# A graph-attention layer on eight cores: single loads for every tile, the last twelve tiles cut after block 5, an epilogue in parts of 3, 3, 1 and 1 blocks

## Chip, cores and metric

The kernel runs on all eight cores of one Trainium2 chip. Each core works on its own 1024 rows and no core waits for another. The metric is the device time of the slowest core in microseconds (us).

## What is computed

The reference is one graph-attention layer over 8192 nodes of 128 features; W, a1, a2, gamma and beta are given.

```python
Wh = h @ W_w.T
si = Wh @ a1
sj = Wh @ a2
e = si[:, None] + sj[None, :]
e = jnp.where(e >= 0, e, NEG_SLOPE * e)
e_masked = jnp.where(adj == 0, FILL_VAL, e)
alpha = jax.nn.softmax(e_masked, axis=1)
agg = alpha @ Wh
elu = jnp.where(agg > 0, agg, jnp.expm1(agg))
return _layer_norm(h + elu, gamma, beta)
```

The kernel sums weighted rows of h first and multiplies by W afterwards, since `alpha @ (h @ W.T)` is `(alpha @ h) @ W.T`.

## The kernel before

A core holds its 1024 rows as eight **blocks** of 128 and goes over the 8192 columns in 64 **tiles** of 128 nodes. A tile is a 128 x 1024 piece of the transposed adjacency matrix (int32, 512 KB), loaded into one of 20 buffers of `adj_sb`. For each tile VectorE makes the weights with one operation (`weights`, L638), and TensorE multiplies them with the scaled rows of x, one **product** per block (L322; in the profile a product is two matmul records), adding up in PSUM (`acc`, 129 columns a block: 128 sums and the softmax's denominator). The rows of x come in 16 loads of 258 KB. VectorE takes scores from them (L586) and ScalarE scales them (L493). The tiles go in four stages of 16; between stages ScalarE rescales `acc` (L487).

All loads are issued by SyncE (SP) on one queue in the order that `loads_of` lists. Tiles 0 to 15 are loaded one by one (`load_one`, L256), tiles 16 to 51 in pairs of 1 MB with one semaphore a pair (`load_adj`, L262), and a pair waits until VectorE has used both buffers. Tiles 52 to 63, the last twelve, are loaded in two pieces each: all twelve **early pieces** (columns of blocks 0 to 4, 320 KB each, SPANS[0]), then all twelve **late pieces** (blocks 5 to 7, 192 KB, SPANS[1]). The small load `tail` (W transposed, gamma and beta, 65 KB) is issued after tile 0's.

The work on each engine stands in a list written out by hand. TensorE's end is:

```python
for t in range(NT - ENDS, NT - BY_BLOCK):
    end_tile(t, 0)
pe.wait_ge(end_ready, ENDS)
for b in range(3):
    end_block(b)
```

So it takes the early pieces of tiles 52 to 57 tile by tile, and then waits until VectorE has made the weights of all twelve early pieces (`end_ready` at 12). From there it goes block by block through tiles 58 to 63, so that blocks get finished one after the other; the late pieces follow in the same way.

The **epilogue** runs in four parts of blocks, PARTS. For a part k, ScalarE copies the sums out of PSUM (`take_sums`, L500), TensorE transposes them (`turn`, L376), ScalarE copies the transposes (`take_turned`, L507), TensorE multiplies by W (`project`, L388), ScalarE makes exp and relu with the reciprocal denominator as the scale (`exponential` L515, `positive` L521). VectorE makes that reciprocal (`invert`, L667 and L670), joins exp, relu and h (`add_exponential` L676, `add_positive` L685), takes mean and variance (`statistics` L693, `moments` L699, `variance` L704), subtracts the mean (`centre` L710) and, after GpSimd's power of -1/2 (`deviation`, L788), multiplies and adds beta (`scale`, L720). SP stores a part when its blocks are scaled (L281). Each engine runs its own list in order, so an instruction that waits holds up all behind it.

`widen_rows` (L335) spreads gamma and beta over the partitions with two matmuls; TensorE does it ahead of tile 2. `warm` (L310) is matmuls on zeros in the opening, where TensorE has nothing else.

Of the kernel before, what the change touches and what calls it, by code (L numbers as in the profile page):

```python
# [32 lines left out]
SPANS = [(0, 5), (5, OWN)]  # L33
AHEAD = 4
FIRST_PAIR = 16
# [10 lines left out]
def loads_of():  # L46

    order = [f"x{n}" for n in range(FIRST_GROUPS)] + ["a0", "tail"]
    for t in range(1, FIRST_PAIR):
        if t - 1 in X_AT:  # L50
            order.append(f"x{X_AT[t - 1]}")
        order.append(f"a{t}")
    for t in range(FIRST_PAIR, NT - ENDS, 2):
        for before in (t - 1, t):
            if before in X_AT:
                order.append(f"x{X_AT[before]}")
        order.append(f"a{t}")
    for c in range(len(SPANS)):
        order += [f"{'bc'[c]}{t}" for t in range(NT - ENDS, NT)]
    return order  # L60


def pieces_of():

    pieces, first = {}, 0
    for load in loads_of():
# [4 lines left out]
        count = 2 if load[0] == "a" and t >= FIRST_PAIR else 1  # L71
        pieces[load] = (first, t, count, c0 * P, c1 * P)
        first += P * count * (c1 - c0) * P
# [3 lines left out]
PARTS = [(0, 3), (3, 5), (5, 7), (7, 8)]  # L77
# [12 lines left out]
def gat_kernel(nc, x_flat, adj_flat, a_and_w, w_t_and_rows, out):  # L90

    ctx = ExitStack()
    with ctx:  # L93
# [65 lines left out]
        adj_loaded = [sem(f"adj_loaded{k}") for k in range(BUFS // 2)]  # L159
        one_loaded = [sem(f'one_loaded{k}') for k in range(FIRST_PAIR)]  # L160
# [81 lines left out]
        def _(sp):  # L242
# [8 lines left out]
            def piece(load):  # L251
                first, t, count, c0, c1 = pieces[load]
                return adj_flat[first:first + P * count * (c1 - c0)].rearrange("(p c) -> p c", p=P)

            def load_one(t):
                sp.dma_start(adj_sb[:, t, :], piece(f"a{t}")).then_inc(one_loaded[t], 16)  # L256

            def load_adj(t):
                if t >= BUFS:

                    sp.wait_ge(e_ready, t + 1 - BUFS + 1)
                sp.dma_start(adj_sb[:, t % BUFS:t % BUFS + 2, :].rearrange("p a r -> p (a r)"),  # L262
                             piece(f"a{t}")).then_inc(
                    adj_loaded[t % BUFS // 2], 16)
# [19 lines left out]
            for load in loads_of():  # L284
# [6 lines left out]
                elif int(load[1:]) < FIRST_PAIR:  # L291
                    load_one(int(load[1:]))
# [8 lines left out]
        def _(pe):  # L301
# [29 lines left out]
            def widen_rows():  # L331

                pe.wait_ge(tail_loaded, 16)
                for n in range(2):
# [70 lines left out]
            warm(5)  # L405
            clear()
            for t in range(NT - ENDS):
                if t - 1 in MAX_AT:
                    column_max(MAX_AT[t - 1])
                if t == 2:  # L410
                    widen_rows()
# [13 lines left out]
            end_block(4, 2, BY_BLOCK)  # L425
            for t in range(NT - ENDS, NT - BY_BLOCK):
                end_tile(t, 1)
                if t == NT - ENDS:
                    turn(1)
                if t == NT - ENDS + 1:  # L430
                    project(1)
            pe.wait_ge(end_ready, 2 * ENDS)
            end_block(5)
# [3 lines left out]
            end_block(7, 3, BY_BLOCK)  # L437
            turn(3)
            project(2)
# [3 lines left out]
        def _(act):  # L443
# [109 lines left out]
            take_sums(1)  # L553
            exponential(0)
            positive(0)
            take_turned(1)
# [4 lines left out]
            take_sums(3)  # L561
            take_turned(3)
            for k in (2, 3):
                exponential(k)
                positive(k)

        @block.vector
        def _(dve):
# [74 lines left out]
            def tile(t):  # L643
# [7 lines left out]
                if t < FIRST_PAIR:  # L651
                    dve.wait_ge(one_loaded[t], 16)
                else:
                    dve.wait_ge(adj_loaded[t % BUFS // 2], 16 * ((t - FIRST_PAIR) // BUFS + 1))
# [80 lines left out]
            dve.wait_ge(one_loaded[0], 16)  # L735
# [109 lines left out]
```

## Time and profile before

| | us |
|---|---|
| median of 3 runs (147.1 to 147.38) | 147.3 |
| the profiled execution | 146.83 |
| its span on the slowest core (core 5) | 145.0 |
| spans of the other cores | 144.1 to 144.7 |
| TensorE busy (share of the span) | 131.0 (90%) |
| VectorE busy | 115.2 (79%) |
| ScalarE busy | 42.8 (30%) |
| loads: 38.44 MB, their packets' share of 16 DMA engines | 81.5% |

The profile tells of one execution, on its slowest core. The span is the time from the core's first to its last instruction, 1.8 us less than that execution's own time. "Busy" for TensorE counts pipelined matmuls, so it says little of how full the array is; the count of records in a stretch says more. The chain of waits is the work that ended last, followed back from the end, step by step, to what released it. Times in the rows are from the span's start.

### The profile page before, as it was taken

What the parts mean: (1) busy time and instruction counts of PE and PEld (TensorE: products, weight loads), DVE (VectorE), ACT (ScalarE), POOL (GpSimd) and SP (SyncE); (2) the same over time, 40 slices, a digit from 0 to 9 for tenths busy, and PEclk for the clock granted to TensorE, in tenths of its full rate; (3) what the DMA queues carried; (4) which work ended last, traced back from release to release, by engine and by line L of the source; (5) the groups of instructions that cost most, each with busy time, mean ns of one, the idle gap of its engine ahead of it and who ended that gap; (6) DMA issues with size and microseconds to landing.
All of it is one profiled execution on the core that took longest, in us unless ns stands there. A gap on an engine that the chain in (4) does not pass through costs nothing.

```text
span 145.0 us, 2947 instructions; the slowest of 8 cores (144.1 to 145.0 us)
## 1 busy us (share of the span) xinstructions
PE 131.0 (90%) x1108; PEld 125.2 (86%) x1108; DVE 115.2 (79%) x304; ACT 42.8 (30%) x141; POOL 4.1 (3%) x12
## 2 busy tenths in 40 slices
PE   4859999999998999999999999999999999989700
PEld 2536899999997999989999999999999999979600
DVE  0498999879849669689998697999998789288193
ACT  3117920000359300000669000025590001460520
POOL 3000000000000000000000000000000000022021
PEclk9999999999999999999999999999999999999965
DMA  4899999999999999999999999999999981002101
GB/s 108 184 301 327 336 328 339 311 366 329 355 335 318 299 310 334 349 321 342 336 346 345 310 349 335 348 339 305 291 358 291 338 271 57 0 0 57 38 0 54
DMA packets 12046, 38.63 MB, mean 266 GB/s; under 512 B 1280, under 2 KB 4096, under 8 KB 9728
## 3 DMA queue, kind: packets, MB, share of 16 engines
q1 hardware_dynamic: 12032, 38.44, 81.5%
q8 instruction: 9, 0.15, 0.4%
q14 instruction: 5, 0.04, 0.1%
HBM read 37.91 MB, written 0.52 MB: 265 GB/s over the span
## 4 chain that ended last, share of the span: by engine, by line
PE 49%; DMA 31%; SPq 8%; DVE 5%; issue 3%; ACT 2%; POOL 1%; POOLq 0%; DVEq 0%
PE acc L322 47%; DMA adj_sb<-adj_flat 31%; SPq L256 4%; SPq L246 3%; DVE wgt L638 2%; ACT work L515 1%; PE p_two L388 1%; ACT agg L521 1%; DVE junk L586 1%; POOL rstd L788 1%; PE p_two L376 0%; POOLq L93 0%; PE p_one L388 0%; SPq L274 0%; DVE agg L685 0%
## 5 line engine op out<-in xcount | busy, mean ns | idle before, releaser
L322 PE MATMUL acc<-x_sb,wgt 128*128 128x129 f32 x896 | 103.4, 276 | 0.7 <-ACT acc L487 0.4
L322 PEld LDWEIGHTS acc<-x_sb,wgt 128*128 128x128 f32 x896 | 101.3, 192 | 2.1 <-DVE wgt L638 1.8
L638 DVE SCALAR_TENSOR_TENSOR wgt<-p_one,g_cols,adj_sb 128x1024 f32<-128x1024 f32 (+2 forms) x44 | 41.3, 987 | 8.5 <-DMA adj_sb<-adj_flat 8.4
L638 DVE SCALAR_TENSOR_TENSOR wgt<-p_two,g_cols,adj_sb 128x1024 f32<-128x1024 f32 (+1 forms) x33 | 40.5, 1247 | 5.2 <-DMA adj_sb<-adj_flat 4.7
L493 ACT ACTIVATE x_sb<-x_sb,q_cols 128x128 f32<-128x128 f32 x56 | 17.2, 417 | 0.1
L459 ACT ACTIVATE g_cols<-gap 128x16 f32<-128x16 f32 x4 | 0.8, 211 | 51.5 <-DVE gap L607 51.5
L322 PEld LDWEIGHTS acc<-own_scaled,wgt 128*128 128x128 f32 x128 | 14.5, 192 | 0.9 <-ACT own_scaled L493 0.5
L322 PE MATMUL acc<-own_scaled,wgt 128*128 128x129 f32 x128 | 15.0, 276 | 0.3 <-DVE wgt L638 0.2
L586 DVE CUSTOM_DVE_ANT_0 junk<-x_sb,work 128x128 f32<-128x128 f32 x64 | 14.5, 284 | 0.0
L487 ACT ACTIVATE acc<-acc,shrink 128x129 f32<-128x129 f32 x24 | 6.4, 357 | 4.7 <-PE acc L322 4.7
L310 PE MATMUL acc<-zeros 128*128 128x387 bf16 x24 | 6.1, 393 | 1.9 <-POOL zeros L796 1.9
L500 ACT COPY sums<-acc 128x258 f32<-128x258 f32 (+2 forms) x4 | 1.5, 374 | 20.0 <-PE acc L322 20.0
L788 POOL TENSOR_TENSOR rstd<-var_eps,minus_half 128x2 f32<-128x2 f32 (+2 forms) x4 | 3.0, 738 | 137.8 <-DVE var_eps L704 137.8
L574 DVE CUSTOM_DVE_ANT_0 junk<-x_sb,work 128x128 f32<-128x128 f32 x8 | 1.8, 287 | 5.7 <-ACT work L525 5.7
L676 DVE SCALAR_TENSOR_TENSOR work<-work,x_sb 128x256 f32<-128x256 f32 (+2 forms) x4 | 1.7, 422 | 5.4 <-ACT work L515 5.4
L310 PEld LDWEIGHTS acc<-zeros 128*128 128x128 bf16 x24 | 2.7, 115 | 3.6 <-POOL zeros L796 1.9
L586 DVE DVE_READ_ACCUMULATOR2_ANT s_cols<- 128x1 f32 x64 | 5.2, 81 | 0.0
L452 ACT ACTIVATE p_two<-agg 128x512 f32<-128x512 f32 x4 | 2.4, 596 | 5.6 <-DVE agg L621 5.6
L452 ACT ACTIVATE p_one<-agg 128x512 f32<-128x512 f32 x4 | 2.4, 601 | 4.9 <-DVE agg L621 4.9
L621 DVE TENSOR_SCALAR agg<-si_sb,top 128x512 f32<-128x512 f32 x7 | 3.4, 479 | 0.0
L317 PEld LDWEIGHTS p_one<-ident,si_cols 128*128 128x128 f32 x16 | 1.9, 189 | 1.5 <-DVE si_cols L574 1.5
L720 DVE SCALAR_TENSOR_TENSOR work<-work,rstd,wide_sb 128x128 f32<-128x128 f32 x8 | 2.4, 346 | 0.9 <-POOL rstd L788 0.8
(58 smaller groups left out, 48.4 us busy)
## 6 DMA issues: line engine op xcount, KB each, us to landing
adj_sb<-adj_flat SPq DMA_DIRECT2D x18, 1024.0 KB, 27.0
adj_sb<-adj_flat SPq DMA_DIRECT2D x16, 512.0 KB, 14.5
x_sb<-x_flat SPq DMA_DIRECT2D x16, 258.0 KB, 16.6
adj_sb<-adj_flat SPq DMA_DIRECT2D x12, 320.0 KB, 21.1
adj_sb<-adj_flat SPq DMA_DIRECT2D x12, 192.0 KB, 11.5
out<-work SPq DMA_DIRECT2D x2, 128.0 KB, 1.9
out<-work SPq DMA_DIRECT2D x1, 192.0 KB, 3.5
aw_sb<-a_and_w SPq DMA_DIRECT2D x1, 65.0 KB, 1.9
```

The lines of the kernel that those rows point to most:

```text
L246: sp.dma_start(x_sb[:, first:first + count, :].rearrange("p b k -> p (b k)"), rows).then_inc(x_loaded[n], 16)
L256: sp.dma_start(adj_sb[:, t, :], piece(f"a{t}")).then_inc(one_loaded[t], 16)
L310: nc.tensor.matmul(acc[:, n % BANKS, 0:3 * DB], zeros[:, 0:P], zeros[:, :], start=True, stop=True, skip_group_check=True)
L322: return nc.tensor.matmul(acc_of(b), wgt[:, t % SLOTS, b * P:(b + 1) * P], table_of(t), start=False, stop=t == NT - 1, skip_group_check=True)
L452: nc.scalar.activation((p_two, p_one)[s % 2][:, halves(h)], rise[:, halves(h)], ACT.Exp, scale=SLOPE - 1.0).then_inc(p_ready, 1)
L487: nc.scalar.activation(acc_of(b), acc_of(b), ACT.Copy, scale=shrink[:, s, b:b + 1]).then_inc(rescaled, 1)
L493: nc.scalar.activation(table_of(t)[:, 0:D], x_sb[:, t, 0:D], ACT.Copy, scale=q_cols[:, t:t + 1]).then_inc(scaled, 1)
L586: ins = nc.vector.tensor_tensor_reduce(junk[:, n % 2, k, :], x_sb[:, t, 0:D], v2_row, 1.0, 0.0, ALU.mult, ALU.add, s_cols[:, t:t + 1])
L621: nc.vector.tensor_scalar(rise[:, halves(h)], si, top_of(s), 0.0, ALU.add, ALU.max).then_inc(rise_ready, 1)
L638: return nc.vector.scalar_tensor_tensor(out=wgt[:, t % SLOTS, part], in0=(p_two, p_one)[s % 2][:, part], scalar=g_cols[:, t:t + 1], in1=ad ...
L720: nc.vector.scalar_tensor_tensor(out=work[:, b, :], in0=work[:, b, :], scalar=rstd[:, b:b + 1], in1=beta_sb[:, :], op0=ALU.mult, op1=ALU.a ...
L788: nc.gpsimd.tensor_tensor(rstd[:, b0:b1], var_eps[:, b0:b1], minus_half[:, b0:b1], ALU.pow).then_inc(rstd_ready, 1)
```

## The change

Tiles 16 to 51 are loaded one by one like the first sixteen, each with a semaphore of its buffer. `tail` is issued ahead of tile 0's load. `widen_rows` moves into TensorE's opening, in place of three warming matmuls. The last twelve tiles are cut after block 5: early pieces of six blocks (384 KB), late pieces of two (128 KB). The epilogue's parts become blocks 0 to 2, 3 to 5, 6, and 7, and the lists of TensorE, ScalarE and VectorE are rewritten for them.

```diff
-SPANS = [(0, 5), (5, OWN)]
+SPANS = [(0, 6), (6, OWN)]
 AHEAD = 4
-FIRST_PAIR = 16
...
-    order = [f"x{n}" for n in range(FIRST_GROUPS)] + ["a0", "tail"]
-    for t in range(1, FIRST_PAIR):
+    order = [f"x{n}" for n in range(FIRST_GROUPS)] + ["tail", "a0"]
+    for t in range(1, NT - ENDS):
         if t - 1 in X_AT:
             order.append(f"x{X_AT[t - 1]}")
-        order.append(f"a{t}")
-    for t in range(FIRST_PAIR, NT - ENDS, 2):
-        for before in (t - 1, t):
-            if before in X_AT:
-                order.append(f"x{X_AT[before]}")
         order.append(f"a{t}")
...
-PARTS = [(0, 3), (3, 5), (5, 7), (7, 8)]
+PARTS = [(0, 3), (3, 6), (6, 7), (7, 8)]
...
             def load_adj(t):
                 if t >= BUFS:
 
-                    sp.wait_ge(e_ready, t + 1 - BUFS + 1)
-                sp.dma_start(adj_sb[:, t % BUFS:t % BUFS + 2, :].rearrange("p a r -> p (a r)"),
-                             piece(f"a{t}")).then_inc(
-                    adj_loaded[t % BUFS // 2], 16)
+                    sp.wait_ge(e_ready, t - BUFS + 1)
+                sp.dma_start(adj_sb[:, t % BUFS, :], piece(f"a{t}")).then_inc(adj_loaded[t % BUFS], 16)
...
             def widen_rows():
 
                 pe.wait_ge(tail_loaded, 16)
+                pe.wait_ge(si_kept, 1)
...
             spread(1)
-            warm(5)
+            widen_rows()
+            warm(2)
             clear()
             for t in range(NT - ENDS):
                 if t - 1 in MAX_AT:
                     column_max(MAX_AT[t - 1])
-                if t == 2:
-                    widen_rows()
                 tile(t)
...
             end_block(4, 2, BY_BLOCK)
+            end_block(5)
             for t in range(NT - ENDS, NT - BY_BLOCK):
                 end_tile(t, 1)
-                if t == NT - ENDS:
+                if t == NT - ENDS + 1:
                     turn(1)
-                if t == NT - ENDS + 1:
+                if t == NT - ENDS + 4:
                     project(1)
             pe.wait_ge(end_ready, 2 * ENDS)
-            end_block(5)
             end_block(6)
             end_block(7, 0, 3)
             turn(2)
             end_block(7, 3, BY_BLOCK)
+            project(2)
             turn(3)
-            project(2)
             project(3)
...
             take_sums(0)
             take_turned(0)
-            take_sums(1)
             exponential(0)
             positive(0)
+            take_sums(1)
             take_turned(1)
             exponential(1)
             positive(1)
             take_sums(2)
             take_turned(2)
             take_sums(3)
+            exponential(2)
+            positive(2)
             take_turned(3)
-            for k in (2, 3):
-                exponential(k)
-                positive(k)
+            exponential(3)
+            positive(3)
...
-            invert(0)
-            for k in range(len(PARTS)):
+            def total(k):
                 add_exponential(k)
-                if k in (1, 3):
-                    scale(k - 1)
                 add_positive(k)
-                if k in (0, 2):
-                    invert(k + 1)
                 statistics(k)
                 moments(k)
                 variance(k)
-                centre(k)
-                if k == 1:
-                    scale(1)
-                    invert(2)
-            scale(len(PARTS) - 1)
+
+            invert(0)
+            total(0)
+            invert(1)
+            centre(0)
+            add_exponential(1)
+            scale(0)
+            add_positive(1)
+            statistics(1)
+            moments(1)
+            variance(1)
+            centre(1)
+            scale(1)
+            invert(2)
+            invert(3)
+            total(2)
+            total(3)
+            centre(2)
+            centre(3)
+            scale(2)
+            scale(3)
```

Three places show how the instructions move. First SP's list of loads and stores from the last full tiles on, before (line numbers are those of each kernel; 128x2048 is a pair of tiles, 128x640 and 128x384 the early and late pieces):

```order
L246 DMA x_sb<-x_flat 128x516
L262 DMA adj_sb<-adj_flat 128x2048 [waits e_ready] x5
L271 DMA adj_sb<-adj_flat 128x640 [waits e_ready] x12
L271 DMA adj_sb<-adj_flat 128x384 x12
L281 DMA out<-work 128x3x128 [waits out_ready]
L281 DMA out<-work 128x2x128 [waits out_ready] x2
L281 DMA out<-work 128x128 [waits out_ready]
```

and in the change:

```order
L238 DMA x_sb<-x_flat 128x516
L251 DMA adj_sb<-adj_flat 128x1024 [waits e_ready] x9
L258 DMA adj_sb<-adj_flat 128x768 [waits e_ready] x12
L258 DMA adj_sb<-adj_flat 128x256 x12
L268 DMA out<-work 128x3x128 [waits out_ready] x2
L268 DMA out<-work 128x128 [waits out_ready] x2
```

The pairs become single tiles, and 64 KB of each of the twelve last tiles move from the late to the early piece.

Second, TensorE's end, from the first projection on (L322 is the products, L376 the transposes, L388 the projections), before:

```order
L388 MATMUL p_two<-wgb_sb,num_t 128x128 x3
L322 MATMUL acc<-x_sb,wgt 128x129 x7
L376 MATMUL p_two<-ident,sums 128x128 x2
L322 MATMUL acc<-x_sb,wgt 128x129 x3
L388 MATMUL p_two<-wgb_sb,num_t 128x128 x2
L322 MATMUL acc<-x_sb,wgt 128x129 x27
L376 MATMUL p_one<-ident,sums 128x128 x2
L322 MATMUL acc<-x_sb,wgt 128x129 x3
L376 MATMUL p_two<-ident,sums 128x128
L388 MATMUL p_one<-wgb_sb,num_t 128x128 x2
L388 MATMUL p_two<-wgb_sb,num_t 128x128
```

and in the change, where the same three are L307, L362 and L374:

```order
L374 MATMUL p_two<-wgb_sb,num_t 128x128 x3
L307 MATMUL acc<-x_sb,wgt 128x129 x14
L362 MATMUL p_two<-ident,sums 128x128 x3
L307 MATMUL acc<-x_sb,wgt 128x129 x6
L374 MATMUL p_two<-wgb_sb,num_t 128x128 x3
L307 MATMUL acc<-x_sb,wgt 128x129 x11
L362 MATMUL p_one<-ident,sums 128x128
L307 MATMUL acc<-x_sb,wgt 128x129 x3
L374 MATMUL p_one<-wgb_sb,num_t 128x128
L362 MATMUL p_two<-ident,sums 128x128
L374 MATMUL p_two<-wgb_sb,num_t 128x128
```

Between the transposes and the projection of part 1 there are now six products instead of three, and behind that projection 14 instead of 30.

Third, VectorE's epilogue from part 1's `add_positive` to the first work on part 2, before:

```order
L685 SCALAR_TENSOR_TENSOR agg<-agg,work 128x256 [waits exp_added,pos_ready]
L693 BN_STATS stats<-agg 128x6 [waits y_ready]
L693 BN_STATS stats<-agg 128x6
L699 BN_AGGR mean_var<-stats 128x2 [waits stats_ready] x2
L704 TENSOR_SCALAR var_eps<-mean_var 128x2 [waits mean_ready]
L710 SCALAR_TENSOR_TENSOR work<-agg,mean_var,wide_sb 128x128 x2
L720 SCALAR_TENSOR_TENSOR work<-work,rstd,wide_sb 128x128 [waits centred,rstd_ready]
L720 SCALAR_TENSOR_TENSOR work<-work,rstd,wide_sb 128x128 [waits centred]
L667 TENSOR_SCALAR den<-sums 128x2 [waits sums_taken]
L670 RECIPROCAL rden<-den 128x2 [waits den_ready]
L676 SCALAR_TENSOR_TENSOR work<-work,x_sb 128x256 [waits exp_ready]
```

and in the change:

```order
L668 SCALAR_TENSOR_TENSOR agg<-agg,work 128x384 [waits exp_added,pos_ready]
L676 BN_STATS stats<-agg 128x6 [waits y_ready]
L676 BN_STATS stats<-agg 128x6 x2
L682 BN_AGGR mean_var<-stats 128x2 [waits stats_ready] x3
L687 TENSOR_SCALAR var_eps<-mean_var 128x3 [waits mean_ready]
L693 SCALAR_TENSOR_TENSOR work<-agg,mean_var,wide_sb 128x128 x3
L703 SCALAR_TENSOR_TENSOR work<-work,rstd,wide_sb 128x128 [waits centred,rstd_ready]
L703 SCALAR_TENSOR_TENSOR work<-work,rstd,wide_sb 128x128 [waits centred] x2
L650 TENSOR_SCALAR den<-sums 128x1 [waits sums_taken]
L653 RECIPROCAL rden<-den 128x1 [waits den_ready]
L650 TENSOR_SCALAR den<-sums 128x1 [waits sums_taken]
L653 RECIPROCAL rden<-den 128x1 [waits den_ready]
```

Part 1 has three blocks instead of two there, and the reciprocals of parts 2 and 3 stand behind part 1's `scale` (L703).

## Rows read from the trace of the kernel before

**Rows 1.** Windows of core 5, columns in the first line.

```profile
core 5: us, PE busy (x) PEld busy (x) DVE busy (x) ACT busy (x) POOL busy (x), PEclk, DMA share, GB/s
20.00:40.00 20.00, 20.00 (x182) 20.00 (x181) 18.07 (x44) 1.70 (x6) 0.00 (x0) 1.00 1.01 339
40.00:70.00 30.00, 29.31 (x251) 28.19 (x250) 23.52 (x52) 7.91 (x28) 0.00 (x0) 1.00 1.00 326
70.00:100.00 30.00, 30.00 (x269) 29.86 (x268) 26.57 (x62) 9.81 (x34) 0.00 (x0) 1.00 0.99 337
100.00:116.00 16.00, 16.00 (x144) 15.86 (x143) 14.50 (x17) 6.64 (x25) 0.00 (x0) 1.00 1.00 315
...
134.00:138.40 4.40, 2.84 (x22) 2.37 (x21) 1.34 (x6) 2.42 (x8) 0.00 (x0) 1.00 0.11 32
138.50:145.00 6.50, 0.00 (x0) 0.00 (x0) 3.73 (x18) 0.62 (x2) 1.31 (x2) 0.50 0.11 30
```

**Rows 2.** Timeline, TensorE of core 5: start, us, instruction, idle before and releaser.

```profile
4.18 1.06 PE L396 MATMUL p_two<-aw_sb 128*128 128x128 f32 x4
...
17.98 0.61 PE L335 MATMUL p_one<-ident,wgb_sb 128*128 128x128 f32 x4
...
44.23 0.60 PE L322 MATMUL acc<-x_sb,wgt 128*128 128x129 f32 x3 [0.40 <-ACT acc L487]
```

**Rows 3.** Timeline, VectorE of core 5, the last twelve tiles.

```profile
114.19 4.21 DVE L638 SCALAR_TENSOR_TENSOR wgt<-p_one,g_cols,adj_sb 128x640 f32<-128x640 f32 x6 [0.17 <-DMA adj_sb<-adj_flat]
119.01 4.82 DVE L638 SCALAR_TENSOR_TENSOR wgt<-p_one,g_cols,adj_sb 128x384 f32<-128x384 f32 x9 [0.61 <-DMA adj_sb<-adj_flat]
```

**Rows 4.** The same timeline on core 4.

```profile
114.76 7.54 DVE L638 SCALAR_TENSOR_TENSOR wgt<-p_one,g_cols,adj_sb 128x640 f32<-128x640 f32 x13 [0.18 <-DMA adj_sb<-adj_flat]
```

**Rows 5.** Groups of instructions of core 5 by form: busy us, mean ns.

```profile
L638 DVE SCALAR_TENSOR_TENSOR wgt<-p_one,g_cols,adj_sb 128x1024 f32<-128x1024 f32 x20 | 24.9, 1278 | 6.4 <-DMA adj_sb<-adj_flat 6.4
L638 DVE SCALAR_TENSOR_TENSOR wgt<-p_one,g_cols,adj_sb 128x640 f32<-128x640 f32 x12 | 10.1, 881 | 1.5 <-DMA adj_sb<-adj_flat 1.4
```

**Rows 6.** Timeline, TensorE of core 0, start of the block-by-block part.

```profile
117.53 5.18 PE L322 MATMUL acc<-x_sb,wgt 128*128 128x129 f32 x44 [0.38 <-DVE wgt L638]
122.54 0.49 PE L376 MATMUL p_two<-ident,sums 128*128 128x128 f32 x3
```

**Rows 7.** Timeline, TensorE of core 5, part 0's transposes and part 1's projection.

```profile
122.79 0.49 PE L376 MATMUL p_two<-ident,sums 128*128 128x128 f32 x3
...
126.49 0.83 PE L322 MATMUL acc<-x_sb,wgt 128*128 128x129 f32 x6
...
128.03 0.71 PE L388 MATMUL p_two<-wgb_sb,num_t 128*128 128x128 f32 x4 [0.70 <-ACT num_t L507]
```

**Rows 8.** The chain of waits of core 5, the last products.

```profile
135.00 0.69 PE acc L322 x6
```

**Rows 9.** Timeline of core 5, epilogue of part 0 (three blocks).

```profile
126.05 0.89 ACT L515 ACTIVATE work<-p_two,rden 128x128 f32<-128x128 f32 x3
...
126.97 0.56 DVE L676 SCALAR_TENSOR_TENSOR work<-work,x_sb 128x384 f32<-128x384 f32 x1 [2.85 <-ACT work L515]
...
127.74 0.56 DVE L685 SCALAR_TENSOR_TENSOR agg<-agg,work 128x384 f32<-128x384 f32 x1 [0.21 <-ACT agg L521]
...
130.61 0.87 DVE L720 SCALAR_TENSOR_TENSOR work<-work,rstd,wide_sb 128x128 f32<-128x128 f32 x3
```

**Rows 10.** Timeline of core 5, epilogue of part 3 (one block).

```profile
136.39 0.27 ACT L507 COPY num_t<-p_two 128x128 f32<-128x128 f32 x1 [0.42 <-PE p_two L376]
136.71 0.49 PE L388 MATMUL p_two<-wgb_sb,num_t 128*128 128x128 f32 x2
...
138.82 0.37 ACT L515 ACTIVATE work<-p_two,rden 128x128 f32<-128x128 f32 x1 [0.84 <-DVE rden L670]
...
140.91 0.28 DVE L685 SCALAR_TENSOR_TENSOR agg<-agg,work 128x128 f32<-128x128 f32 x1
...
142.62 0.35 DVE L720 SCALAR_TENSOR_TENSOR work<-work,rstd,wide_sb 128x128 f32<-128x128 f32 x1 [0.44 <-POOL rstd L788]
```

More of the change, by code:

```diff
@@ L70, in pieces_of @@
         c0, c1 = (0, OWN) if load[0] == "a" else SPANS["bc".index(load[0])]
-        count = 2 if load[0] == "a" and t >= FIRST_PAIR else 1
-        pieces[load] = (first, t, count, c0 * P, c1 * P)
-        first += P * count * (c1 - c0) * P
+        pieces[load] = (first, t, c0 * P, c1 * P)
+        first += P * (c1 - c0) * P
     return pieces
-PARTS = [(0, 3), (3, 5), (5, 7), (7, 8)]
+PARTS = [(0, 3), (3, 6), (6, 7), (7, 8)]
 def stage_of(t):
@@ L158, in gat_kernel @@
         rows_ready = sem("rows_ready")
-        adj_loaded = [sem(f"adj_loaded{k}") for k in range(BUFS // 2)]
-        one_loaded = [sem(f'one_loaded{k}') for k in range(FIRST_PAIR)]
+        adj_loaded = [sem(f"adj_loaded{k}") for k in range(BUFS)]
         early_loaded = [sem(f'early_loaded{k}') for k in range(ENDS)]
@@ L251, in piece @@
             def piece(load):
[L252 to L256, printed above, removed]
+                first, t, c0, c1 = pieces[load]
+                return adj_flat[first:first + P * (c1 - c0)].rearrange("(p c) -> p c", p=P)
             def load_adj(t):
                 if t >= BUFS:
-                    sp.wait_ge(e_ready, t + 1 - BUFS + 1)
-                sp.dma_start(adj_sb[:, t % BUFS:t % BUFS + 2, :].rearrange("p a r -> p (a r)"),
-                             piece(f"a{t}")).then_inc(
-                    adj_loaded[t % BUFS // 2], 16)
+                    sp.wait_ge(e_ready, t - BUFS + 1)
+                sp.dma_start(adj_sb[:, t % BUFS, :], piece(f"a{t}")).then_inc(adj_loaded[t % BUFS], 16)
             def load_end(t, c):
@@ L290, in _ @@
                     load_end(int(load[1:]), "bc".index(load[0]))
-                elif int(load[1:]) < FIRST_PAIR:
-                    load_one(int(load[1:]))
                 else:
@@ L650, in tile @@
                     dve.wait_ge(p_ready, 2 * (s + 1))
[L651 to L654, printed above, removed]
+                dve.wait_ge(adj_loaded[t % BUFS], 16 * (t // BUFS + 1))
                 weights(t, slice(0, ROWS)).then_inc(e_ready, 1)
@@ L734, in _ @@
             dve.wait_ge(g_ready, 1)
-            dve.wait_ge(one_loaded[0], 16)
+            dve.wait_ge(adj_loaded[0], 16)
             for h in range(2):
@@ L840 @@
         adj_t = rows.reshape(ROWS, NT, P).transpose(2, 1, 0)
-        adj_flat = np.concatenate([adj_t[:, t:t + n, c0:c1].reshape(-1) for _, t, n, c0, c1 in pieces_of().values()])
+        adj_flat = np.concatenate([adj_t[:, t, c0:c1].reshape(-1) for _, t, c0, c1 in pieces_of().values()])
         maps.append({"x_flat": x_flat, "adj_flat": adj_flat, **shared})
```

## The prediction, made before the changed kernel had run

> **What bounds the kernel now.** I read the windows first. TensorE's records come at a steady pace: 269 in the 30 us from 70 to 100, one every 0.1115 us, so a product is 0.223 us. In the 30 us before there are only 251 [rows 1]. The DMA share is 1.00 or close to it from 20 to 116 us, while the rate is 315 to 339 GB/s [rows 1]. So two things run side by side at nearly the same speed: a DMA stream that never rests, and TensorE, which works on what has landed. Whatever TensorE gains it keeps only as long as it does not catch up with the loads.
>
> Next the timeline. TensorE's stalls are short: 0.40 us at 44.23, for example [rows 2]. The one place where it must have a whole set of loads is the end of the early pieces. On core 5 the block-by-block part began without a wait: on core 0 it took 5.01 us from its first record to part 0's transposes (44 records, 0.114 us each) [rows 6], and on core 5 those transposes stand at 122.79 [rows 7], so it began at 117.78. On core 0 it did wait, 0.38 us, for VectorE's last early weights [rows 6]. So this margin is about zero already.
>
> Last, the chain of waits: the products end at 135.00 + 0.69 = 135.69 [rows 8], and the last `scale` at 142.97 [rows 10]. The tail behind the products is 7.28 us, ScalarE and VectorE in turn.
>
> **The change, part by part** (core 5, this one execution: 146.83 us with a span of 145.0; the median is 0.47 us above it, and I add the difference to the median).
>
> *Single loads.* The 18 records missing from 40 to 70 [rows 1] are 18 x 0.1115 = 2.0 us of stalls, and they stand where pairs are consumed: both halves of a pair land together, so the first comes half a pair late. With single loads it comes some 1.5 us earlier (512 KB at 326 to 339 GB/s), more than the longest stall. I take -2.0 us on TensorE; at worst 0. SP gets 18 more issues, but the single loads up to 38 us were kept up with at a DMA share of 1.01 [rows 1], so nothing for these. The rate itself I leave as it is: 339 GB/s where the moves are mostly single tiles, 326 and 337 where they are pairs [rows 1]. The Trainium skill ("DMA: Bandwidth & Descriptors", section "Bandwidth") advises batching a DMA to 1 MiB or more for most of the peak rate, which speaks against this edit; the windows here show no gain from the larger loads.
>
> *Opening.* `widen_rows` leaves the stream of products: four records at 17.98 [rows 2], 4 x 0.1115 = -0.45 us. In the opening it replaces three warming matmuls, work on zeros with no consumer, so it costs nothing there; if `tail` came late it would delay the first product, but it now goes ahead of tile 0's load on the queue, which itself moves by one 65 KB load and is needed only once the scores are through. Nothing for that.
>
> *The cut after block 5.* TensorE now takes six products instead of five from tiles 52 to 57: 12 more records, +1.37 us. So it reaches the wait for the early weights at 117.78 - 2.0 - 0.45 + 1.37 = 116.7. What it waits for comes later. The early pieces are now 12 x 384 = 4608 KB. In the old order that many bytes of the last twelve tiles are 12 x 320 + 4 x 192 KB, so the last early piece lands when the fourth late piece did. VectorE's group of six at 114.19 is three early and three late ones, and the nine from 119.01 begin, after a wait for the DMA, with the fourth [rows 3]. So: 119.0 on core 5. On core 4 VectorE had no such wait, and 13 operations from 114.76 put the fourth late one near 117.2 [rows 4]; that is the other end among the cores. Behind it comes one operation of 768 columns: between 0.881 us for 640 and 1.278 for 1024 [rows 5], 1.01 by interpolation, and a hand-over that I take as under 0.1. The block-by-block part begins at 120.1 on core 5 and 118.4 on core 4. **TensorE stands still for about 3.4 us on core 5 and 1.7 on core 4.** Everything gained before is used up there, and the start is +2.3 us on core 5.
>
> *After that point.* 60 products remain instead of 66: -1.37 us. Part 1's projection no longer stalls: before, six records from 126.49 were through at 127.17, the projection began at 128.03 [rows 7], and it was picked up slowly, -0.95 in all; now six products, 1.3 us, lie between transposes and projection instead of three, and the wait was 0.70 [rows 7]. Its third block adds three records, +0.34, part 2 loses one, -0.11. Sum for the end of the products: +2.3 - 1.37 - 0.95 + 0.23 = **+0.2 us**.
>
> *The tail.* Parts 2 and 3 are now one block each, which looks like a gain, but VectorE gets to them late. Part 1's projection ends 3.25 us ahead of the last product (28 records and a transpose). Call that T. VectorE's `add_exponential` is at T + 0.92 and takes 0.56, part 0's `scale` is now queued behind it, 0.87, `add_positive` starts at T + 2.35 and 2.7 us later `scale` of part 1 (2.87 in [rows 9], less the two small operations of a reciprocal that stood between), 0.87 long: T + 5.9. Only then come the reciprocals that part 2's exp waits for: exp at T + 6.35. From there by [rows 10]: exp, relu and the copy of part 3's transposes, each some 0.27 behind the other, to T + 7.2; projection 0.5; exp and relu 0.65; `add_positive` to the end of the last `scale` 2.06. That is T + 10.4, or 7.15 us behind the last product, against 7.28. I take 0; it is -2.5 if the reciprocals were ready when the products end.
>
> *The clock.* While products run the granted clock is 1.00 of 2.4 GHz. After them, with TensorE busy for 2.84 of 4.40 us and then no more, it is 0.50 [rows 1], 1.2 GHz. Stalls up to the 0.40 us above did not lower it; one of 2 to 3.4 us does not occur in the trace. At the start, matmuls of the products' kind ran four in 1.06 us, 0.265 each [rows 2], 0.15 more than 0.114. No row tells how long a low stretch lasts once work resumes. The nearest from below are these four, 1.06 us at the slow pace in the opening, 0.6 us lost; from above the 6.5 us at the end, 24 records instead of 57, 3.7 us lost. TensorE is at full work again right after the standstill, as it was in the opening and never again at the end, so I take a value nearer to the lower: **+1.4**; 0 if the clock does not fall, and 2.5 for the range's upper end. The Trainium skill ("TensorE: Matmul & The Clock Gate", section "Why this matters for your kernels") warns that an idle gap between bursts of matmuls brings the low clock back; the end of this trace agrees, and no gap inside it is long enough to test it.
>
> The latest of eight cores need not be also the one that loses most by the clock, and core 5 was the latest here: -0.4. Sum: +0.2 + 0 + 1.4 - 0.4 = +1.2 us, 147.3 + 1.2 = **148.5 us**.
>
> **The rivals.**
> 1. *Standstill without a fall of the clock.* All else as above: +0.2 - 0.4 = -0.2, 147.1 us, no change that can be measured. For it: every gap seen so far kept the clock. Against it: at the end TensorE's last records are those at 136.71 [rows 10] and the clock is low from 138.5 on [rows 1].
> 2. *Faster: the early pieces land sooner.* The price is the DMA pace from 100 to 116 us. That window moved 315 GB/s; at the 337 of the window before [rows 1] its 16 us would be 1.0 us shorter, the wait on most cores would shrink to 1 us or so, too short to touch the clock, and the end comes 1.2 us earlier: 146.1. It decides where the last early piece lands before about 118 on the latest core. The larger packets of 3072 bytes a row speak for it, the full DMA share against.
> 3. *Single loads are slower.* By the skill's rule above the loads would come late everywhere. If the rate from 38 to 118 us were 315, the lowest of the windows, instead of 330 [rows 1], the last early piece comes 3.8 us later: 151 or more. The 339 GB/s of single tiles speak against it.
>
> **Chances.** Forecast 0.45, rival 1 0.22, rival 2 0.28, rival 3 0.05. A difference under 0.2%, 0.3 us, cannot be told from no change. Slower: forecast, rival 3 and a little of rival 1, 0.53. Same: most of rival 1, 0.17. Faster: rival 2 and the rest, 0.30. The range leaves out rival 3 and the faster half of rival 2: from 146.4 to 149.6, the upper end with a clock loss of 2.5 us. The forecast's own range is 147.9 to 149.6.
>
> **What would show it.** In the new profile: a wait of TensorE for VectorE's weights of 768 columns, 1.5 to 3.5 us long, near 117 to 120 us on every core; a granted clock of 0.50 on some cores right behind it, with records 0.265 us apart; no missing records from 40 to 70; VectorE's reciprocals of part 2 some 2.5 us behind the last product, and ScalarE idle until then. I am wrong if TensorE passes the early pieces with less than 1 us of wait, or if the clock stays at 1.00 through it.

## The result, and the profile after

The changed kernel takes 150.44 us (median of 6 runs, 148.81 to 151.57) against 147.34 for the kernel before in the same session: a ratio of 1.0169, 95% interval 1.0133 to 1.0205. Ratios here and below leave out executions in the slow state (here the one of 151.57 us), so they are not the quotients of the medians. The kernel is slower, as forecast, but by 3.1 us between the medians, or 2.5 by the ratio, instead of 1.2, and outside the range (146.4 to 149.6). The profiled execution, 148.81 us, was the fastest of the six, so its trace shows less than the usual loss; its spans are 145.9 to 146.9 us.

The windows of its slowest core, core 6 (columns as in [rows 1]):

```profile
20.00:40.00 20.00, 20.00 (x181) 20.00 (x181) 18.05 (x44) 1.70 (x6) 0.00 (x0) 1.00 1.00 333
40.00:70.00 30.00, 30.00 (x268) 29.85 (x268) 26.22 (x58) 9.63 (x34) 0.00 (x0) 1.00 0.99 325
70.00:100.00 30.00, 30.00 (x269) 29.85 (x268) 25.90 (x57) 9.10 (x33) 0.00 (x0) 1.00 1.00 325
100.00:116.00 16.00, 16.00 (x144) 15.85 (x143) 12.78 (x13) 5.66 (x20) 0.00 (x0) 1.00 1.00 326
117.30:120.10 2.80, 0.20 (x2) 0.01 (x1) 2.55 (x4) 0.00 (x0) 0.00 (x0) 0.91 0.96 314
120.20:123.00 2.80, 2.80 (x13) 2.80 (x14) 2.67 (x7) 0.00 (x0) 0.00 (x0) 0.50 0.23 74
123.20:126.00 2.80, 2.80 (x28) 2.80 (x27) 1.85 (x5) 0.15 (x1) 0.00 (x0) 1.00 0.01 3
```

Four things answer to [rows 1]. The stalls from 40 to 70 are mostly gone: 268 records here, 262 to 269 over the cores, where there were 251 to 259. From 70 to 100 the DMA share is as high as before, but the engines move 325 GB/s instead of 337. At 117.3 TensorE has nothing to do. And behind that its clock is 0.50, half of 2.4 GHz: 13 records in 2.8 us, one every 0.215 us, where the next window has 28.

The timeline of TensorE on core 6, the standstill (it answers to [rows 6]):

```profile
115.33 2.17 PE L307 MATMUL acc<-x_sb,wgt 128*128 128x129 f32 x18
120.18 5.07 PE L307 MATMUL acc<-x_sb,wgt 128*128 128x129 f32 x31 [2.68 <-DVE wgt L624]
```

The row names VectorE's weights. VectorE's timeline on that core shows whom VectorE waits for (it answers to [rows 3]):

```profile
112.59 3.89 DVE L624 SCALAR_TENSOR_TENSOR wgt<-p_one,g_cols,adj_sb 128x768 f32<-128x768 f32 x4 [0.56 <-DMA adj_sb<-adj_flat]
116.89 1.02 DVE L624 SCALAR_TENSOR_TENSOR wgt<-p_one,g_cols,adj_sb 128x768 f32<-128x768 f32 x1 [0.41 <-DMA adj_sb<-adj_flat]
118.15 6.11 DVE L624 SCALAR_TENSOR_TENSOR wgt<-p_one,g_cols,adj_sb 128x768 f32<-128x768 f32 x12 [0.25 <-DMA adj_sb<-adj_flat]
```

VectorE is short of pieces too, so the load is the cause. The chain of waits says the same: a DMA of 16.89 us up to 118.15, two operations of weights, then the products.

```profile
101.17 16.89 DMA adj_sb<-adj_flat
118.15 0.91 DVE wgt L624
119.11 1.03 DVE wgt L624
120.18 6.52 PE acc L307 x44
```

Every core shows this; TensorE is idle for 1.97 to 3.26 us (the bracket of the timeline, 2.68 here). The clock fell on four cores (0, 3, 4, 6). From the start of the block part to the end of the products those four took 17.11 to 17.41 us; the four whose clock stayed took 15.77, core 5 from 120.72 to 136.50. So a fall costs 1.3 to 1.6 us.

The tail, from the timeline of core 6 (it answers to [rows 10]):

```profile
136.46 0.83 PE L307 MATMUL acc<-x_sb,wgt 128*128 128x129 f32 x6
...
138.96 0.88 DVE L703 SCALAR_TENSOR_TENSOR work<-work,rstd,wide_sb 128x128 f32<-128x128 f32 x3 [0.23 <-POOL rstd L782]
139.76 0.15 DVE L650 TENSOR_SCALAR den<-sums 128x1 f32<-128x1 f32 x1
139.94 0.16 DVE L653 RECIPROCAL rden<-den 128x1 f32<-128x1 f32 x1
...
140.19 0.37 ACT L500 ACTIVATE work<-p_one,rden 128x128 f32<-128x128 f32 x1 [2.60 <-DVE rden L653]
...
144.12 0.62 DVE L703 SCALAR_TENSOR_TENSOR work<-work,rstd,wide_sb 128x128 f32<-128x128 f32 x2
```

The products end at 136.46 + 0.83 = 137.29. ScalarE is idle for 2.60 us until the reciprocal of part 2, which is queued behind part 1's `scale`. The tail is 7.45 us there (7.25 to 7.45 over the cores); worked out in the same way it is 7.30 or 7.31 on every core before.

### The profile page after: what moved, and what is told of

Read it like the earlier page. It is cut to its first block, busy times and chain, and to the rows that moved or that the text cites. A ratio compares the mean times of both kernels' runs of the same rounds, so it can differ in the third digit from the quotient of the medians.

```text
span 146.9 us, 2960 instructions; the slowest of 8 cores (145.9 to 146.9 us)
## 1 busy us (share of the span) xinstructions
PE 131.9 (90%) x1105; PEld 126.4 (86%) x1105; DVE 116.6 (79%) x304; ACT 43.0 (29%) x141; POOL 4.0 (3%) x12
## 4 chain that ended last, share of the span: by engine, by line
DMA 61%; DVE 11%; SPq 11%; PE 9%; issue 3%; POOL 1%; ACT 1%; POOLq 0%; DVEq 0%; ACTq 0%
DMA adj_sb<-adj_flat 61%; PE acc L307 8%; SPq L251 7%; DVE wgt L624 7%; SPq L238 3%; DVE work L703 1%; POOL rstd L782 1%; PE p_two L374 1%; ACT work L500 1%; DVE stats L676 1%; DVE agg L607 1%; DVE agg L668 1%; PE p_two L362 0%; POOLq L86 0%; SPq L258 0%
## 5 line engine op out<-in xcount | busy, mean ns | idle before, releaser
L307 PE MATMUL acc<-x_sb,wgt 128*128 128x129 f32 x896 | 103.9, 277 | 2.7 <-DVE wgt L624 2.7
L307 PEld LDWEIGHTS acc<-x_sb,wgt 128*128 128x128 f32 x896 | 102.5, 194 | 3.3 <-DVE wgt L624 2.9
L624 DVE SCALAR_TENSOR_TENSOR wgt<-p_one,g_cols,adj_sb 128x1024 f32<-128x1024 f32 (+2 forms) x44 | 42.3, 990 | 7.7 <-DMA adj_sb<-adj_flat 7.4
L624 DVE SCALAR_TENSOR_TENSOR wgt<-p_two,g_cols,adj_sb 128x1024 f32<-128x1024 f32 (+1 forms) x33 | 41.0, 1247 | 6.1 <-DMA adj_sb<-adj_flat 5.6
L307 PEld LDWEIGHTS acc<-own_scaled,wgt 128*128 128x128 f32 x128 | 14.5, 192 | 1.1 <-DVE wgt L624 0.6
L307 PE MATMUL acc<-own_scaled,wgt 128*128 128x129 f32 x128 | 15.0, 277 | 0.4 <-DVE wgt L624 0.4
L485 ACT COPY sums<-acc 128x387 f32<-128x387 f32 (+1 forms) x4 | 1.5, 375 | 20.3 <-PE acc L307 20.1
L782 POOL TENSOR_TENSOR rstd<-var_eps,minus_half 128x3 f32<-128x3 f32 (+1 forms) x4 | 2.9, 726 | 139.6 <-DVE var_eps L687 139.6
L659 DVE SCALAR_TENSOR_TENSOR work<-work,x_sb 128x384 f32<-128x384 f32 (+1 forms) x4 | 1.7, 426 | 5.2 <-ACT work L500 5.2
L374 PE MATMUL p_two<-wgb_sb,num_t 128*128 128x128 f32 x14 | 2.5, 307 | 3.0 <-ACT num_t L492 3.0
L374 PEld LDWEIGHTS p_two<-wgb_sb,num_t 128*128 128x128 f32 x14 | 2.0, 208 | 3.2 <-ACT num_t L492 3.2
```

The source lines that it names most:

```text
L307: return nc.tensor.matmul(acc_of(b), wgt[:, t % SLOTS, b * P:(b + 1) * P], table_of(t), start=False, stop=t == NT - 1, skip_group_check=True)
L374: mm = nc.tensor.matmul(blocks_of(k, proj_ps[k])[:, b - b0, :], num_t[:, b, :], wt_sb[:, :], start=True, stop=True)
L624: return nc.vector.scalar_tensor_tensor(out=wgt[:, t % SLOTS, part], in0=(p_two, p_one)[s % 2][:, part], scalar=g_cols[:, t:t + 1], in1=ad ...
L782: nc.gpsimd.tensor_tensor(rstd[:, b0:b1], var_eps[:, b0:b1], minus_half[:, b0:b1], ALU.pow).then_inc(rstd_ready, 1)
```

## The experiments

The twelve runs are in three sets of four, each on one chip; times differ between chips (the kernel before takes 149.4, 147.6 and 149.4 us), so I compare ratios, and times within a set. A load counts as landed when the last of its sixteen DMA engines has signalled. Theory 1: the fall of the clock behind the standstill costs the slowest core 1.5 us or more. Theory 4: single loads move fewer bytes per us from 70 us on, so that the last early piece lands late. The rivals were that the cut alone makes it late, that the low clock costs nothing, and that the tail decides.

### First set: the parts of the change

**fill**: the change, with twelve matmuls of zeros in the standstill, into a PSUM bank that nobody uses then.

```diff
+            fill(12)
             pe.wait_ge(end_ready, ENDS)
```

> The changed kernel with twelve matmuls on zeros (about 2 us) put into TensorE's list between the early pieces of tile 57 and the wait for all twelve early pieces. Theory 1 (the standstill lowers the clock, and that is part of the loss): the wait for VectorE still ends at 119 to 121 us, but the granted clock stays at 1.00 behind it on all cores; the slowest core gains 1.5 to 2.5 us on the changed kernel, 147.5 to 148.5 us, ratio to before 1.001 to 1.008. Theory 2 (only the later start counts, the low clock costs nothing that is on the path): no difference to the changed kernel, 149.8 us, ratio 1.017.

**singles**: the kernel before with single loads and the new opening; old cut, old epilogue.

```diff
-    for t in range(FIRST_PAIR, NT - ENDS, 2):
...
-            warm(5)
+            widen_rows()
+            warm(2)
...
-                if t == 2:
-                    widen_rows()
```

> The kernel before with the single loads, tail's load ahead of tile 0's and widen_rows in the opening; cut and epilogue as before. Theory 1 (what TensorE gains is lost in a standstill behind the early pieces): TensorE is at the wait near 115.3 us instead of 117.8, waits 1.5 to 2.5 us, goes on near 117.5, and on some cores the clock falls: 147.3 to 149 us, middle 148. Theory 3 (the gain of the single loads stays and only the cut costs time): 145 to 146.5 us. Theory 4 (single loads slow the whole stream): the last early piece lands 0.9 us or more later than before, near 117, and the time is 149 or more.

**cut**: the other half, namely the new cut and epilogue on the kernel before, with its pairs and its opening.

```diff
-SPANS = [(0, 5), (5, OWN)]
+SPANS = [(0, 6), (6, OWN)]
...
-PARTS = [(0, 3), (3, 5), (5, 7), (7, 8)]
+PARTS = [(0, 3), (3, 6), (6, 7), (7, 8)]
```

> The changed kernel with the pairs of tiles, the old place of tail and of widen_rows put back; that leaves the cut after block 5 and the epilogue in parts of 3, 3, 1 and 1. Theory 1: TensorE reaches the wait near 119.1 us, the last early piece lands near 118.5, so it waits 0.5 to 1.5 us, too short for the clock to fall; the end is 0.2 to 0.9 us later than before, 147.5 to 148.3 us. Theory 3 (the cut and the epilogue are the whole loss): 149.5 us or more, with the clock low or the tail longer than the 7.5 us of before.

**invert**: the change, with the reciprocals of parts 2 and 3 ahead of part 1's last two steps.

```diff
             variance(1)
+            invert(2)
+            invert(3)
             centre(1)
             scale(1)
-            invert(2)
-            invert(3)
```

> The changed kernel with the reciprocals of parts 2 and 3 moved ahead of part 1's centre and scale in VectorE's list. Theory 1 (the tail's length is set by VectorE's order): part 2's exp starts about 1.9 us sooner behind the last product, the tail gets 0.9 us shorter (6.7 instead of 7.6 us), so 148.9 us where the changed kernel has 149.8. Rival (the tail is bound by ScalarE and the two projections): unchanged, 149.8.

| | us | ratio, 95% interval | last early piece lands, mean of cores | cores whose clock fell behind the wait |
|---|---|---|---|---|
| fill | 152.22 | 1.0183, 1.0131 to 1.0235 | 121.8 | 1 |
| singles | 151.61 | 1.0140, 1.0085 to 1.0196 | 119.0 (320 KB pieces) | 4 |
| cut | 149.54 | 1.0002, 0.9977 to 1.0027 | 120.5 | 1 |
| invert | 152.70 | 1.0199, 1.0134 to 1.0264 | 121.9 | 6 |

The cut and the new epilogue alone cost nothing that can be measured. The single loads with the new opening cost 1.4% alone, as theory 4 had it, although TensorE there waits for pieces of the old, smaller size; on its slowest core, by TensorE's timeline:

```profile
113.77 5.53 PE L307 MATMUL acc<-x_sb,wgt 128*128 128x129 f32 x48
121.79 2.63 PE L307 MATMUL acc<-x_sb,wgt 128*128 128x129 f32 x12 [2.50 <-DVE wgt L623]
```

With the same cut, the last early piece lands 1.3 us later with single loads (fill and invert) than with pairs (cut). The fill kept the clock on 7 of 8 cores, and yet its ratio is the 1.017 that was expected if the low clock cost nothing. But there was no run of the unaltered change on that chip (on another it took 1.0265, below), and the ratio is not told apart from invert's: inconclusive on the price of the fall, so I repeated it below. The reciprocals did what they were to do: in the timeline of invert's core 7 exp of part 2 now waits 0.71 us, and the tail is 6.45 us.

```profile
143.16 0.37 ACT L500 ACTIVATE work<-p_one,rden 128x128 f32<-128x128 f32 x1 [0.71 <-DVE rden L653]
...
147.98 0.62 DVE L703 SCALAR_TENSOR_TENSOR work<-work,rstd,wide_sb 128x128 f32<-128x128 f32 x2
```

That is 1.0 us off the tail, against a loss of 3 us: the tail is not where the time went.

### Second set: size and place

**before2** and **after2**: the two kernels again, side by side.

> The kernel before again, for a trace from the same chip as the runs beside it. All theories: no wait of TensorE over 1 us at the end of the early pieces, clock at 1.00 until the products end; its landings are the measure for the single loads beside it.

> The changed kernel again, on the same chip as the runs beside it. Theory 1 (standstill and low clock): a wait of 2.2 us or more on every core, the clock at 0.50 behind it on half of the cores or more, ratio 1.015 to 1.03. Theory 4 (single loads move fewer bytes in the same time): from 70 to 100 us 2 to 4% less GB/s than before2 at the same DMA share, and the last bytes of the last twelve tiles land 1 to 1.5 us later.

**halves**: the change, each full tile as two loads of 64 partitions.

```diff
-                sp.dma_start(adj_sb[:, t % BUFS, :], piece(f"a{t}")).then_inc(adj_loaded[t % BUFS], 16)
+                whole = piece(f"a{t}")
+                for h in range(2):
+                    rows = slice(h * P // 2, (h + 1) * P // 2)
+                    sp.dma_start(adj_sb[rows, t % BUFS, :], whole[rows, :]).then_inc(adj_loaded[t % BUFS], 16)
```

> The changed kernel with each full tile loaded by two DMAs of 64 partitions, 256 KB each: the same packets, twice the DMAs. Theory 4a (each DMA costs the stream a fixed time, some 70 ns, which is what 18 more of them cost the change): 52 more DMAs put the last early piece another 3 to 4 us later than in after2. Theory 4b (the smaller packets cost it, 4096 instead of 8192 bytes, not the number of DMAs): the landings are those of after2 to within 0.7 us.

**four**: the single loads and the opening kept; the last twelve tiles cut after block 4, so that an early piece is 256 KB and less has to be complete before TensorE goes block by block. The epilogue's parts are 3, 2, 2 and 1 blocks, and part 2's reciprocal stands ahead of part 1's last two steps, as in invert.

```diff
-SPANS = [(0, 6), (6, OWN)]
+SPANS = [(0, 4), (4, OWN)]
...
-PARTS = [(0, 3), (3, 6), (6, 7), (7, 8)]
+PARTS = [(0, 3), (3, 5), (5, 7), (7, 8)]
```

> Single loads and the new opening, but the last twelve tiles cut after block 4 instead of 6 (early pieces of 256 KB, blocks 0 to 3; late pieces of blocks 4 to 7), parts of 3, 2, 2 and 1 blocks as before, and VectorE's totals of parts 2 and 3 one after the other. Theory 1 (what decides is that TensorE must not reach the wait before the last early piece): 1.6 MB less stand ahead of the wait than in the changed kernel, so the last early piece lands 4.5 to 5 us earlier, TensorE gets there 2.7 us earlier, and the wait shrinks to under 1 us; clock at 1.00; 2 to 2.8 us faster than before, ratio 0.981 to 0.987. Theory 4 alone (the single loads lose more than they gain, wherever the cut is): same as before or slower.

before2 took 147.15 us; after2 150.12, ratio 1.0195 (1.0130 to 1.0260); halves 177.6 in a single run; **four 144.93, ratio 0.9821 (0.9782 to 0.9860), faster than both kernels.**

Windows of before2's core 4 and of after2's core 2:

```profile
40.00:70.00 30.00, 29.60 (x256) 28.70 (x255) 23.63 (x54) 8.43 (x30) 0.00 (x0) 1.00 0.99 325
70.00:100.00 30.00, 30.00 (x269) 29.85 (x269) 26.14 (x62) 9.14 (x31) 0.00 (x0) 1.00 0.99 337
```

```profile
40.00:70.00 30.00, 30.00 (x268) 29.85 (x268) 26.69 (x58) 9.93 (x35) 0.00 (x0) 1.00 1.00 323
70.00:100.00 30.00, 30.00 (x269) 29.85 (x268) 25.70 (x57) 8.70 (x31) 0.00 (x0) 1.00 1.00 325
117.60:121.20 3.60, 0.25 (x3) 0.06 (x1) 2.90 (x4) 0.00 (x0) 0.00 (x0) 0.98 0.95 303
121.40:124.20 2.80, 2.80 (x13) 2.80 (x14) 2.80 (x8) 0.00 (x0) 0.00 (x0) 0.50 0.18 61
```

The two rates of the first pair of traces come again, at an equal share. TensorE was idle for 2.29 to 3.46 us on every core of after2, and the clock fell on seven of them; core 0, which kept it, has the shortest span, 145.7 us against 146.6 to 148.2. The last early piece landed at 119.45 in the mean; in before2 as many bytes of the last twelve tiles, up to the fourth late piece, were there at 118.75.

halves says nothing on what it was made for. It has twice as many loads, and each writes half as many partitions; the windows of its core 5 show 239 GB/s at a share of 1.05. Which of the two slowed the stream is not shown. So the number of loads was not varied by itself, and both theories on it missed.

```profile
70.00:100.00 30.00, 25.55 (x202) 23.16 (x200) 19.95 (x37) 8.69 (x30) 0.00 (x0) 1.00 1.05 239
```

In four TensorE is never idle between 105 and 125 us. Its last early piece lands at 112.9 to 114.8, and the weights of the early pieces are done only 0.1 to 0.8 us before the block part begins. Its clock is 1.00 to the end of the products. The tail is 6.70 us where before2 has 7.30 or 7.31, so 0.6 of the 2.6 us that it gains on the kernel before are the tail's. On its slowest core TensorE's timeline runs from 111.81 to part 0's transposes without a gap:

```profile
111.81 9.09 PE L307 MATMUL acc<-x_sb,wgt 128*128 128x129 f32 x79
120.73 0.49 PE L362 MATMUL p_two<-ident,sums 128*128 128x128 f32 x3
```

### Third set: each price by itself

**after3**: the change again, as the control on this chip.

> The changed kernel once more, as the control of the three runs beside it. Both theories: ratio to the kernel before 1.015 to 1.025; every core waits 2.2 to 3.7 us for the last early piece, and the granted clock falls to 0.5 behind it on at least half of the cores, for 3.4 us, which costs each of them 1.5 to 1.75 us.

**fill16**: fill with sixteen matmuls instead of twelve.

> Sixteen matmuls of zeros (some 2.6 us of TensorE work at 0.16 us each) stand in the wait for the last early piece. Theory 1 (the clock falls because TensorE stood still, and the fall costs the slowest core 1.5 us or more): the clock stays at 1.00 behind the wait on nearly all cores, the work from the start of the block part to the last product takes 15.6 us everywhere instead of 17.3 on cores that fell, and the run comes out 1.5 to 2 us under the control, at a ratio of 1.005 to 1.010. Theory 2 (the low clock costs nothing that the stream of weights would not have cost anyway): equal to the control within 0.3 us.

**late_pairs**: the change, with tiles 32 to 51 in pairs again.

```diff
+PAIRS = 32
...
+                count = 2 if t >= PAIRS else 1
...
-                    sp.wait_ge(e_ready, t - BUFS + 1)
-                sp.dma_start(adj_sb[:, t % BUFS, :], piece(f"a{t}")).then_inc(adj_loaded[t % BUFS], 16)
+                    sp.wait_ge(e_ready, t + count - 1 - BUFS + 1)
+                sp.dma_start(adj_sb[:, t % BUFS:t % BUFS + count, :].rearrange("p a r -> p (a r)"),
...
```

> Full tiles from 32 on come in pairs again (1 MB loads of 8192-B packets), those ahead of them singly. Theory 4 (512-KB loads move fewer bytes per us from 70 to 100 us, 325 GB/s where pairs moved 337, so the last early piece lands late): the rate from 70 to 100 us is back at about 337 GB/s, the last early piece lands 1.0 to 1.3 us sooner than in the control, the wait for it is as much shorter, fewer cores lose their clock, and the run takes 148.2 to 149. Rival (the cut into 12-tile columns alone makes that piece late): equal to the control within 0.3 us.

**four_pairs**: four, with the loads in the order and the pairs of the kernel before.

```diff
+FIRST_PAIR = 16
...
+    for t in range(FIRST_PAIR, NT - ENDS, 2):
```

> The kernel with the two column sets (0,4) and (4,8), but with its full tiles in pairs as in the kernel before; the new opening stays. Theory 5 (there the early half lands before it is needed, so what counts is that pairs hold TensorE up between 40 and 70 us by some 2 us): those stalls return and the run takes 1.5 to 2 us more than the single-load version, about 146.5, a ratio of 0.993. Rival (single loads give nothing there, for the stream of weights sets the end): equal to the single-load version at 144.9, a ratio of 0.982, or a little under it.

| | us | ratio, 95% interval | last early piece lands, mean of cores | cores whose clock fell behind the wait |
|---|---|---|---|---|
| after3 | 153.31 | 1.0265, 1.0232 to 1.0298 | 122.1 | 8 |
| fill16 | 152.27 | 1.0154, 1.0110 to 1.0197 | 122.2 | 2 |
| late_pairs | 149.67 | 1.0022, 0.9998 to 1.0046 | 120.1 | 0 |
| four_pairs | 147.67 | 0.9890, 0.9861 to 0.9919 | 114.7 (256 KB pieces) | 0 |

The windows of core 4, first in after3, then in fill16, then in late_pairs:

```profile
70.00:100.00 30.00, 29.99 (x265) 29.62 (x265) 25.37 (x57) 8.60 (x31) 0.00 (x0) 1.00 0.99 321
118.40:122.10 3.70, 0.22 (x2) 0.03 (x1) 3.24 (x5) 0.00 (x0) 0.00 (x0) 1.00 0.99 320
...
123.20:126.00 2.80, 2.80 (x15) 2.80 (x15) 2.80 (x9) 0.00 (x0) 0.00 (x0) 0.50 0.15 50
```

```profile
123.40:126.20 2.80, 2.80 (x25) 2.80 (x26) 2.56 (x7) 0.00 (x0) 0.00 (x0) 1.00 0.18 61
```

```profile
70.00:100.00 30.00, 28.02 (x245) 27.39 (x244) 23.69 (x56) 8.10 (x29) 0.00 (x0) 1.00 0.99 329
122.30:125.10 2.80, 2.80 (x25) 2.80 (x26) 2.80 (x8) 0.00 (x0) 0.00 (x0) 1.00 0.38 116
```

fill16 isolates the clock. The profile is of its longest run, 154.74 us. In it the last early piece lands when the control's does, and the block part takes 15.77 or 15.78 us on the six cores that kept their clock, where the control takes 17.34 to 18.57. The ratio is 0.0111 lower, 1.7 us of 149.35, and the two intervals do not meet. This is theory 1's size, and with two cores still falling it is rather too small; that the low clock costs nothing is ruled out. (The ratio itself was expected lower, but the control is higher on this chip as well.)

late_pairs changes SP's loads alone. The piece lands 2.0 us earlier than in the control, no clock falls, and the ratio is 1.0022, 3.6 us less. The wait shrinks from 2.4 to 4.2 us to 1.4 at most, not by the piece alone: the stalls of pairs are back as well, 245 records against 265 from 70 to 100 us, so TensorE comes to it later. In the mean of the cores the last product ends 3.7 us earlier than in the control (137.25 against 140.91); 1.9 of it is the block part (15.77 us on the cores that waited, against 17.63), the rest the earlier start. That the size of the loads makes the piece late is shown, with a larger effect than I had expected (1.0 to 1.3 us).

The lower rate is only part of the 2.0 us: 321 GB/s from 70 to 100 us against 329, not the 337 that theory 4 had. A load is shared by sixteen engines, and in the mean of their signals the last early piece lands 0.7 us earlier than in the control (117.76 against 118.43). The rest is the last of the sixteen: its signal comes 6.3 us behind the first in the control and 4.8 in late_pairs. Why the engines drift further apart there is open.

So of the 0.0265 of the control, 0.0111 goes with the fill, another 0.0132 with the pairs, and 0.0022 stays. The split between clock and late loads is rough: two cores still fell in fill16 and none in late_pairs, so a part of the 0.0132 is the clock's.

four_pairs tests the other side of the single loads. The windows of core 0, first of four, then of four_pairs:

```profile
40.00:70.00 30.00, 30.00 (x269) 29.85 (x268) 25.73 (x58) 9.20 (x33) 0.00 (x0) 1.00 0.99 326
```

```profile
40.00:70.00 30.00, 28.71 (x243) 27.56 (x243) 23.91 (x57) 8.22 (x30) 0.00 (x0) 1.00 0.99 321
```

The stalls are back (241 to 252 records over the cores, against 261 to 269), and its ratio is 0.0069 higher, 1.0 us, over two chips: single loads do gain there, though less than the 1.5 to 2 us that I expected. Single tiles to 31, pairs from 32 and the cut after block 4 together were not tried.

## Why the prediction was right or wrong

- **The standstill: right in place, cause and nearly in size.** A wait for the weights of 768 columns stands on every core at 117 to 120 us, 1.97 to 3.26 us long, against 1.7 to 3.4. It was right as well that nothing gained ahead of it is kept. The block part began at 120.72 on core 5, where 120.1 was forecast, and took 15.77 us at the full clock, against 15.8 (135.9 less 120.1).
- **"The rate itself I leave as it is": this is the step that failed.** I read 339 GB/s for single tiles in the window from 20 to 40 and 326 and 337 for pairs [rows 1] as one pace. They are windows of different stretches, and the stretch decides: from 40 to 70 both move much the same (before2's core 4 325 GB/s, after2's core 2 323), from 70 to 100 pairs move 337 and singles 325. The forecast takes the last early piece to land with the fourth late piece of the kernel before. In the mean of the cores that one landed at 118.15 us in its first trace and 118.75 in before2; the last early piece came at 119.0 and 119.45, 0.85 and 0.7 us later, by late_pairs 2.0 on a slower chip. The evidence for a dear single load could only have come from the stretch in which the edit acts. Rival 3 had this mechanism with a chance of 0.05 and a loss of 3.8 us, everywhere; it came in one part of the stream, with a fifth to a half of that loss. The rule of the Trainium skill that I weighed there ("DMA: Bandwidth & Descriptors", section "Bandwidth": batch to 1 MiB or more) agrees with the windows from 70 to 100 us, and not with those from 40 to 70.
- **The fall of the clock: right in kind, a little small.** I took 1.4 us; the block part took 1.3 to 1.6 longer in the profile after, and fill16 gives 1.7. That 1.4 came so near is luck in part: it was picked between 0.6 and 3.7 without a row for it. The pace of 0.265 us a record was misread, as it spreads the whole length of four records over four; records came 0.215 apart. Rival 1, a standstill without a fall, is what half of the cores show in the profile after, and no core of after3. The Trainium skill ("TensorE: Matmul & The Clock Gate", section "Why this matters for your kernels") warns of such a gap between bursts of matmuls; the cores that fell agree, while four cores of the profile after stood still as well and kept the clock.
- **"The latest core need not be also the one that loses most by the clock", -0.4: wrong.** Every core stood still, so four to eight of the eight lost their clock in one execution, and the slowest core was each time among them.
- **The tail, taken at 0: right.** It was 7.25 to 7.45 where it had been 7.30, with the wait for the reciprocals in its forecast place. The gain of splitting off block 6 was there to be had: invert shows 1.0 us of it, of the 2.5 named.
- **Opening and the stalls of pairs: the first as forecast, the second too large.** The first products begin at 13.87 us on core 5 in both traces. Of the 18 records missing there from 40 to 70, 12 are back (263), which is 1.3 us and not 2.0; both gains end in the standstill, so the time does not show it.
- **Rival 2, early pieces sooner.** Its window did move faster, 326 GB/s instead of 315 from 100 to 116 us. What had been lost from 70 to 100 was more.

The sum with the measured terms: 0.7 to 0.85 us for the later landing, 0.2 for the clock, 0.4 for the latest core and 0.15 for the tail are 1.45 to 1.6 us on top of 148.5, so about 150.0. Measured were 150.44, and in the second set 2.6 us more than the kernel before (150.12 against 147.56), which is 149.9 on 147.3. The loads are the largest of these terms, the latest core the next. How many cores lose their clock differs from execution to execution, and I can't forecast it.

## What to carry to other kernels

Where a stream of loads and an engine run at the same pace, as here, a gain on the engine turns into a wait at the first place that needs a whole set of loads; make the set smaller (four: early pieces of four blocks) before making the engine faster. The price of a load's size is read from the stretch in which it will act, not from another one of the same trace. A standstill inside a dense stretch costs its own length and, on the cores whose clock falls behind it, another 1.3 to 1.7 us here; work on zeros in the gap bought that second part back on 6 or 7 of 8 cores.

## What the runs showed of the hardware that was not expected

- The length of the standstill did not decide whether the clock fell. In the profile after, it fell behind 1.97 and 2.21 us of idle time (cores 3 and 4) and stayed behind 2.76 and 3.26 (cores 1 and 7). Most of the low stretches lasted 3.4 us; two cores of after3 and one each of invert and fill16 had one of 6.8.
- A DMA share of 1.00 says nothing of the rate: it stood beside 315 to 339 GB/s in the kernel before, and 1.05 stood beside 239 in halves, with loads of 256 KB onto 64 partitions each.
- Loads of 4096 bytes a row are as fast as those of 8192 from 40 to 70 us, and 2 to 4% slower from 70 to 100. In the mean of the cores the difference stands mostly between 85 and 100 us (339 and 320 GB/s before and after, 341 and 314 in before2 and after2). What differs between these stretches is open.
- The sixteen engines of one load do not finish together: the first and the last signal of the last early piece were 4.8 us apart in late_pairs, 5.1 in the profile after and 6.3 in after3. The rate alone does not tell when a load is complete.
